# A gated attention and block-quantised feed-forward kernel: another order of loads, transposes and additions, and zero products near the end

## What was changed

It leaves the arithmetic as it is. (1) SyncE's list: the transposes of the weights and of the first x stand between the loads of x, and the last x loads between transposes of h. (2) The accumulations that add `res_mean` to x for slot 3 and later wait until `h_amax` of an earlier tile is done. (3) After the projection of tile 27 and of each of the next three tiles TensorE runs six products of zeros into a bank that nobody reads any more. (4) The lists of TensorE, ScalarE, VectorE and GpSimd are in another order. (5) The load of `bv` has a semaphore of its own, apart from `bk` and `bq`, and the count that some of ScalarE's steps wait for from VectorE's first fills is one higher.

```diff
@@ -77,8 +77,6 @@
     IDLE = 1
     BLANKS = 5
 
-    IDLE = 0
-
     Y_AFTER, Y_SPLIT = 9, 0
 
     with ExitStack() as stack:
...
@@ -275,14 +273,14 @@
 
             load_ctx(); load_bo(); load_w(0); load_square(wo_sb, Wo, wo_in); load_x(0); load_w(1); load_x(1)
             load_other_ctx(); load_w(2); load_x(6); load_square(wk_sb, Wk, wk_in); load_square(wq_sb, Wq, wq_in)
-            load_w(3); load_x(2); load_x(7); load_x(3); load_x(4); load_x(5); load_x(10); load_x(8); load_x(9)
-            load_x(11); turn_w(1); turn_w(0); turn_x(0); turn_w(2); turn_w(3); turn_x(1); turn_h(0); turn_h(1)
-            turn_h(2); store(0); turn_h(3); turn_x(2); turn_h(4); turn_x(3); turn_h(5); turn_h(6); turn_h(7)
-            turn_h(8); turn_h(9); store(1); turn_h(10); store(2); turn_h(11); turn_x(4); turn_h(12); store(3)
-            turn_h(13); turn_x(5); store(4); turn_h(14); turn_h(15); turn_h(16); turn_x(6); turn_h(17); turn_h(18)
-            turn_h(19); turn_h(20); turn_h(21); store(5); turn_h(22); store(6); store(7); turn_x(7); turn_h(23)
-            turn_h(24); turn_h(25); turn_h(26); turn_x(8); store(8); turn_h(27); turn_h(28); turn_h(29); store(9)
-            turn_h(30); store(10); turn_h(31); store(11)
+            load_w(3); load_x(2); load_x(7); turn_w(0); load_x(3); turn_w(1); load_x(4); load_x(5); turn_w(2)
+            turn_x(0); turn_w(3); turn_x(1); turn_h(0); load_x(10); turn_h(1); load_x(8); store(0); turn_x(2)
+            turn_h(2); turn_h(3); turn_h(4); load_x(9); turn_h(5); load_x(11); turn_h(6); turn_x(3); turn_h(7)
+            store(1); turn_h(8); turn_h(9); store(2); turn_x(4); turn_h(10); turn_h(11); turn_h(12); turn_h(13)
+            turn_h(14); store(3); turn_x(5); store(4); turn_h(15); turn_h(16); turn_h(17); turn_h(18); turn_x(6)
+            turn_h(19); turn_h(20); store(5); turn_h(21); store(6); store(7); turn_x(7); turn_h(22); turn_h(23)
+            turn_h(24); turn_h(25); turn_h(26); turn_x(8); turn_h(27); store(8); turn_h(28); turn_h(29); store(9)
+            turn_h(30); turn_h(31); store(10); store(11)
             for s in (NS - 2, NS - 1):
                 sp.wait_ge(stored[s % 2], 16 * of_parity(STORES, s))
@@ -373,18 +371,26 @@
                 n = SEG_TILE[g]
                 pool.wait_ge(x_in[g], 16)
                 pool.wait_ge(res_done, b + 1)
+                if s >= 3:
+
+                    pool.wait_ge(h_amax_done, FIRST_TILE[s] - 7)
                 pool.dma_start(xin[:, n:n + k, :], res_mean[:, b, None, :].broadcast_to([P, k, D]), accum_op=ALU.add)\
                     .then_inc(x1_in[g], 16)
 
-            constants(); split_biases(); add_means(1); rstd_x(0); att_rstd(0); add_bo(0); rstd_x(1); add_means(2)
-            add_means(3); att_rstd(1); att_rstd(2); add_means(5); add_means(4); add_bo(1); mean_x(2); att_rstd(3)
-            add_means(8); add_means(9); rstd_late(2); mean_x(3); rstd_late(3); add_bo(2); mean_x(4); rstd_late(4)
-            add_bo(3); mean_x(5); mean_x(6); rstd_late(5); rstd_late(6); mean_x(7); rstd_late(7); mean_x(8)
+            constants(); split_biases(); add_means(1); rstd_x(0); att_rstd(0); add_bo(0); att_rstd(1); rstd_x(1)
+            add_bo(1); add_means(2); mean_x(2); add_means(4); rstd_late(2); add_means(3); att_rstd(2); mean_x(3)
+            add_means(5); add_bo(2); rstd_late(3); mean_x(4); rstd_late(4); att_rstd(3); add_bo(3); mean_x(5)
...
+            rstd_late(5); add_means(8); mean_x(6); rstd_late(6); add_means(9); mean_x(7); rstd_late(7); mean_x(8)
             rstd_late(8)
 
         @block.tensor
         def _(pe):
             mm, tr = nc.tensor.matmul, nc.tensor.transpose
+
+            def late_products(n):
+                pe.wait_ge(pT_sb, NU * B)
+                for _ in range(n):
+                    mm(lower[:, 0, :], idle[:, 0:P], idle[:, :], start=True, stop=True)
 
             def idle_products(n):
                 pe.wait_ge(blank, 1)
@@ -567,23 +573,24 @@
                 last.then_inc(y_mm, 1)
 
             idle_products(8); turn_ctx(0); idle_products(2); mean_values(0); idle_products(3); project_mean(0)
-            turn_ctx(1); turn_ctx(2); turn_ctx(3); mean_values(1); project_mean(1); turn_rows(0); fc(0); project_q(0)
-            project_mean(2); fc(1); project_k(0); project_v(0); project_mean(3); scores(0, 0); fc(2); scores(0, 1)
-            fc(3); scores(0, 2); fc(4); scores(0, 3); scores(0, 4); proj(0); proj(1); proj(2); turn_probs(0, 0)
-            turn_probs(0, 1); proj(3); turn_probs(0, 2); turn_probs(0, 3); fc(5); turn_probs(0, 4); turn_probs(0, 5)
-            fc(6); fc(7); turn_rows(1); fc(8); project_k(1); project_q(1); fc(9); weigh_values(0); project_v(1)
-            project_attention(0); scores(1, 0); fc(10); scores(1, 1); fc(11); scores(1, 2); proj(4); scores(1, 3)
-            proj(5); scores(1, 4); fc(12); proj(6); turn_probs(1, 0); proj(7); turn_probs(1, 1); proj(8); proj(9)
-            turn_probs(1, 2); turn_probs(1, 3); proj(10); turn_probs(1, 4); fc(13); turn_probs(1, 5); turn_rows(2)
-            weigh_values(1); project_q(2); project_attention(1); proj(11); project_v(2); project_k(2); fc(14)
-            scores(2, 0); fc(15); scores(2, 1); fc(16); scores(2, 2); proj(12); scores(2, 3); proj(13); scores(2, 4)
-            fc(17); turn_probs(2, 0); turn_probs(2, 1); turn_probs(2, 2); turn_probs(2, 3); fc(18); turn_probs(2, 4)
-            proj(14); proj(15); fc(19); turn_probs(2, 5); fc(20); turn_rows(3); weigh_values(2); project_q(3)
-            project_k(3); project_attention(2); project_v(3); fc(21); scores(3, 0); proj(16); scores(3, 1); fc(22)
-            scores(3, 2); fc(23); scores(3, 3); proj(17); scores(3, 4); proj(18); proj(19); proj(20); turn_probs(3, 0)
-            proj(21); turn_probs(3, 1); turn_probs(3, 2); turn_probs(3, 3); proj(22); turn_probs(3, 4); fc(24)
-            turn_probs(3, 5); fc(25); weigh_values(3); fc(26); project_attention(3); proj(23); fc(27); proj(24)
-            fc(28); fc(29); proj(25); proj(26); fc(30); fc(31); proj(27); proj(28); proj(29); proj(30); proj(31)
+            turn_ctx(1); turn_ctx(2); turn_ctx(3); mean_values(1); turn_rows(0); project_k(0); project_mean(1)
+            project_q(0); fc(0); project_mean(2); project_v(0); project_mean(3); fc(1); scores(0, 0); fc(2)
+            scores(0, 1); fc(3); scores(0, 2); fc(4); scores(0, 3); proj(0); scores(0, 4); turn_probs(0, 0)
+            turn_probs(0, 1); proj(1); turn_probs(0, 2); fc(5); turn_probs(0, 3); fc(6); turn_probs(0, 4); proj(2)
+            fc(7); turn_probs(0, 5); turn_rows(1); fc(8); weigh_values(0); project_q(1); project_attention(0)
+            project_k(1); project_v(1); fc(9); scores(1, 0); proj(3); scores(1, 1); proj(4); scores(1, 2); proj(5)
+            scores(1, 3); scores(1, 4); proj(6); fc(10); proj(7); turn_probs(1, 0); turn_probs(1, 1); proj(8); proj(9)
+            turn_probs(1, 2); turn_probs(1, 3); fc(11); turn_probs(1, 4); fc(12); turn_probs(1, 5); turn_rows(2)
+            fc(13); weigh_values(1); project_q(2); project_attention(1); project_k(2); project_v(2); fc(14); proj(10)
+            scores(2, 0); fc(15); scores(2, 1); fc(16); scores(2, 2); proj(11); scores(2, 3); fc(17); scores(2, 4)
+            proj(12); proj(13); proj(14); turn_probs(2, 0); turn_probs(2, 1); turn_probs(2, 2); turn_probs(2, 3)
+            fc(18); turn_probs(2, 4); proj(15); fc(19); turn_probs(2, 5); turn_rows(3); fc(20); project_q(3)
+            project_k(3); weigh_values(2); project_v(3); project_attention(2); scores(3, 0); fc(21); scores(3, 1)
+            proj(16); scores(3, 2); proj(17); scores(3, 3); proj(18); scores(3, 4); fc(22); proj(19); proj(20)
+            turn_probs(3, 0); turn_probs(3, 1); proj(21); turn_probs(3, 2); turn_probs(3, 3); turn_probs(3, 4); fc(23)
+            turn_probs(3, 5); fc(24); fc(25); weigh_values(3); fc(26); project_attention(3); proj(22); fc(27)
+            proj(23); fc(28); proj(24); fc(29); proj(25); fc(30); proj(26); fc(31); proj(27); late_products(6)
+            proj(28); late_products(6); proj(29); late_products(6); proj(30); late_products(6); proj(31)
 
         @block.scalar
         def _(act):
@@ -596,10 +603,14 @@
             def load_wv():
                 act.dma_start(wv_sb[:, :, :], Wv.rearrange("(c p) n -> p c n", p=P)).then_inc(wv_in, 16)
 
+            def load_bv():
+                act.dma_start(bv_sb[:, :], bv.rearrange("(c p) -> p c", p=P), allow_slow_non_contiguous=True)\
+                    .then_inc(bv_in, 16)
+
             def load_columns():
-                for a, source in ((bv_sb, bv), (bk_sb, bk), (bq_sb, bq)):
+                for a, source in ((bk_sb, bk), (bq_sb, bq)):
                     act.dma_start(a[:, :], source.rearrange("(c p) -> p c", p=P), allow_slow_non_contiguous=True)\
-                        .then_inc(bkv_in, 16)
+                        .then_inc(bkq_in, 16)
 
             def load_rows():
```

(93 more changed lines are left out.)

57 lines of the change are left out of this document (4 added, 53 removed).

## The computation

```python
def block_quant(v, m_bits, bk):               # 32 values of the last dimension share an exponent
    vb = v.reshape(*lead, K // bk, bk)
    amax = jnp.max(jnp.abs(vb), axis=-1, keepdims=True)
    e = jnp.floor(jnp.log2(jnp.maximum(amax, tiny)))
    scale = jnp.exp2(e - m_bits)
    return (jnp.round(vb / scale) * scale).reshape(v.shape)

def attention(q, ctx):                        # 16 heads of 16, B, S, D = 4, 1024, 256; 154 context rows
    qh, kh, vh = heads(q @ Wq + bq), heads(ctx @ Wk + bk), heads(ctx @ Wv + bv)
    logits = einsum('bhqd,bhkd->bhqk', qh, kh) / sqrt(16)
    b = i >= j - 154 + 1024                   # query i sees key j: the first 870 queries see none
    attn = softmax(logits * b - 1e10 * (1 - b))
    return merge(einsum('bhqk,bhkd->bhqd', attn, vh)) @ Wo + bo

def ffn(x):
    h = gelu(block_quant(x, 3, 32) @ block_quant(w_fc, 3, 32).T + b_fc)          # 256 -> 1024
    return block_quant(h, 3, 32) @ block_quant(w_proj, 3, 32).T + b_proj         # 1024 -> 256

x = x + tanh(g_xattn[0]) * attention(layernorm(x), ctx_1024)
x = x + tanh(g_ffn[0]) * ffn(layernorm(x))
```

## The kernel as it stood

| | before |
|---|---|
| time, median of 3 (lowest to highest) | 225.94 us (220.95 to 226.37) |
| profiled execution, time / span | 221.04 us / 219.3 us |
| busy: VectorE, TensorE, ScalarE, GpSimd | 187.6, 171.1, 154.8, 42.3 us |
| VectorE busy in 0 to 20, 20 to 40, 40 to 60 us | 15.35, 15.43, 16.70 us |
| VectorE busy in 180 to 200, 200 to 219.3 us | 19.90, 10.43 us |
| granted TensorE clock in 180 to 200, 200 to 219.3 us | 0.87, 0.67 of full speed |

### Profiler output for the unedited kernel

The page is one execution under the profiler, slowest core; times in us unless marked ns, Lnnn a source line. Parts: engine busy times, 40 slices in busy tenths (PEclk is TensorE's granted clock), DMA queues, the critical chain, the costliest instruction groups (busy, mean ns, idle before and its releaser), DMA issues.

```text
span 219.3 us, 3857 instructions
## 1 busy us (share of the span) xinstructions
PE 171.1 (78%) x1237; PEld 107.8 (49%) x1237; DVE 187.6 (86%) x388; ACT 154.8 (71%) x489; POOL 42.3 (19%) x78
## 2 busy tenths in 40 slices
PE   7765544979679799998898973999997699949463
PEld 2432411844446365566584542667556456423331
DVE  7679688677987999999993799999799999999931
ACT  0313427699999999899898999987589984923000
POOL 3083157159103020200020204000430000300000
PEclk9999999999967999999999996799999999976955
DMA  2999999999960319249479002625526535058661
GB/s 53 329 338 343 290 300 194 142 159 152 181 132 12 69 21 136 58 96 161 129 121 171 0 3 50 142 49 58 90 51 144 160 79 89 11 107 204 99 144 48
DMA packets 63622, 28.03 MB, mean 128 GB/s; under 512 B 48522, under 2 KB 63346, under 8 KB 63602
## 3 DMA queue, kind: packets, MB, share of 16 engines
q1 hardware_dynamic: 58050, 23.58, 49.3%
q0 software_dynamic: 4016, 3.93, 12.3%
q10 hardware_dynamic: 1536, 0.28, 0.7%
HBM read 8.11 MB, written 4.19 MB: 56 GB/s over the span
## 4 chain that ended last, share of the span: by engine, by line
DVE 22%; issue 21%; DMA 14%; PE 14%; SPq 14%; ACT 10%; POOL 3%; POOLq 0%; DVEq 0%; ACTq 0%
DMA hqT<-hq 13%; SPq L222 7%; PE y_ps L566 5%; DVE h_amax L978 4%; DVE hq L1005 4%; ACT h L749 3%; SPq L251 3%; DVE hqi L996 3%; PE fc_ps L549 3%; ACT qdiag L678 3%; DVE neg_max L884 3%; DMA xqT<-xq 2%; PE fc_ps L547 2%; DVE probs L902 2%; DVE xqi L964 1%
## 5 line engine op out<-in xcount | busy, mean ns | idle before, releaser
L566 PE MATMUL y_ps<-wprojT,hqT 128*128 128x256 bf16 x256 | 37.9, 298 | 14.5 <-DMA hqT<-hq 14.5
L978 DVE TENSOR_REDUCE h_amax<-h 128x32 f32<-128x1024 f32 x32 | 38.9, 1214 | 12.0 <-ACT h L749 11.9
L749 ACT ACTIVATE h<-fc_ps 128x512 f32<-128x512 f32 x64 | 37.4, 629 | 11.0 <-PE fc_ps L549 10.4
L549 PE MATMUL fc_ps<-wfcT,xqT 128*128 128x512 bf16 x128 | 40.4, 398 | 0.0
L996 DVE TENSOR_TENSOR hqi<-h,h_inv 128x1024 int16<-128x1024 f32 x32 | 39.0, 1218 | 0.3
L566 PEld LDWEIGHTS y_ps<-wprojT,hqT 128*128 128x128 bf16 x256 | 26.0, 105 | 23.2 <-DMA hqT<-hq 18.3
L547 PE MATMUL fc_ps<-bias,ones_b 96*128 96x512 bf16 x64 | 25.9, 404 | 6.9 <-DMA xqT<-xq 6.1
L1005 DVE TENSOR_TENSOR hq<-hqi,h_pow 128x1024 bf16<-128x1024 int16 x32 | 21.7, 682 | 0.0
L549 PEld LDWEIGHTS fc_ps<-wfcT,xqT 128*128 128x128 bf16 x128 | 13.1, 102 | 12.7 <-issue 2.4
L739 ACT ACTIVATE xn<-xin,shift,rstd 128x256 f32<-128x256 f32 x32 | 17.0, 611 | 3.3 <-DVE shift L932 2.0
L1016 DVE SCALAR_TENSOR_TENSOR result<-y_ps,gate_y,xin 128x512 f32<-128x512 f32 x16 | 11.8, 741 | 7.9 <-PE y_ps L566 7.9
(11 more groups left out here) (138 smaller groups left out, 355.3 us busy)
## 6 DMA issues: line engine op xcount, KB each, us to landing
xin<-in_x SPq DMA_DIRECT2D x8, 256.0 KB, 10.0
xin<-in_x SPq DMA_DIRECT2D x4, 512.0 KB, 10.1
xin<-res_mean POOLq DMA_DIRECT2D x4, 512.0 KB, 7.3
out<-result SPq DMA_DIRECT2D x8, 256.0 KB, 2.3
out<-result SPq DMA_DIRECT2D x4, 512.0 KB, 3.1
wfc_raw<-in_L_ffn_w_fc SPq DMA_DIRECT2D x2, 512.0 KB, 7.5
wproj_raw<-in_L_ffn_w_proj SPq DMA_DIRECT2D x2, 512.0 KB, 8.6
xin<-gated_bo POOLq DMA_DIRECT2D x4, 256.0 KB, 5.2
```

What stands on the lines that cost most here:

```text
L549: last = mm(fc_ps[i][:, :], xqT[:, s % 2, KC * t + c, :], wfcT[:, 4 * i:4 * i + 4, c, :], start=False, stop=(c == KC - 1))
L566: last = mm(y, hqT[:, n % TBUF, c, :], wprojT[:, c, :], start=False, stop=(c == HC - 1))
L749: run(h[:, n % HBUF, i * HALF:(i + 1) * HALF].rearrange("p (n w k) -> p n k w", w=BLK, k=PAIR), fc_ps[i][:, :].rearrange("p (n k w) -> p n ...
L978: red(h_amax[:, n % HBUF, :].rearrange("p (n k) -> p n k", k=PAIR), h[:, n % HBUF, :].rearrange("p (n w k) -> p n k w", w=BLK, k=PAIR), AX ...
```

## Forecast, written ahead of the run

The prediction took VectorE, busy 86% of the 219.3 us span, as the bound. Gains of 2.5 + 1.5 + 2.2 = 6.2 us, less 1.5, took 4.7 off 221.0 us; it predicted 216.5 us, 210.5 to 223.5.

## Measured

The kernel after took 226.7 us (median of six, 225.7 to 228.44), the kernel before 224.94 us (median of six, 220.26 to 226.49). Executions of the kernel before lie near 220.5 us or near 225 us, and the ratio compares the undisturbed ones alone, so it is larger than the ratio of the medians. The profiled executions took 221.04 and 227.15 us, their spans are 219.3 and 225.4 us.

What follows compares the result with a forecast made beforehand.

Steps and rivals of the forecast that it cites:

- The transpose of the first x goes out between the loads: Start, SyncE's queue: of the 4.1 us the first quantised x waits for its transpose, some 2.5 us go.
- The first transpose of h: First projection: this transpose falls from 9.06 us towards 4.08, 5 us sooner; counted as 1.5 for VectorE's idle time.
- The last scale without the addition ahead of it: End, VectorE: the scale of tile 31 no longer waits behind the addition of tiles 28 and 29; 1.4 us go.
- Zero products: End, TensorE: zero products hold the clock up, so the last projection takes 1.05 us instead of 1.89; 0.8 us saved.
- new waits in the reordered middle: Middle of the kernel: an allowance of 1.5 us for new waits, taken off the 6.2 us of gains.
- The strongest way to slower: First gelu late on ScalarE, transposes of h behind loads; VectorE starves by 6 us, 227 us; slower overall 0.14.

## Review

### Why the prediction was wrong

The prediction was 216.5 us (its terms give 216.3), from 210.5 to 223.5, with 0.58 for faster; the kernel took 226.7 us against 224.94, and by the ratio (1.0189 to 1.0339) it is slower.

**The main cause: behind the first 75 us the new lists make ScalarE's list, with the statistics of x that it gets from GpSimd, the path that sets the end.** The prediction took VectorE as the bound and asked only which of its idle stretches would close. With the old lists up to 75 us and the new ones behind, the start was that of the kernel before to 0.1 us, and the kernel still took 226.17 us, a ratio of 1.0197 (1.0021 to 1.0372) where the whole change has 1.0264. Its span was 224.4 us; a second trace of the kernel before has 218.6 us, the changed kernel 225.4. Between the scale of tile 4 and the last quantised tile VectorE was idle 14.4 us there instead of 8.9, and busy 127.7 instead of 126.7. The chain of waits shows what moved in the changed kernel: VectorE's share fell from 22% (21% in the second trace) to 4%, ScalarE's rose from 10% (17%) to 33%, GpSimd's from 3% to 12%. That the new lists lose the time is shown by the run; by which of their steps is read from the traces, and the exponentials of the scores (9% of the chain) and the gelus (7%) are on that path beside the squares and the normalisation of x (4% each). Two things in the traces point to the statistics.

First, a slot of x is normalised later, close ahead of its use: the normalisation of slots 3 to 7 began at 71.7, 91.0, 124.0, 139.9 and 162.7 us before, and at 84.2, 99.7, 129.4, 151.6 and 168.8 us after. In slots 4 and 7 the quantised x followed its first reduction by 17.9 and 11.4 us before, by 5.9 and 6.3 us after. So little slack is left for the statistics ahead of it, and ScalarE waits 5.5 us for GpSimd's `shift`, the last of these statistics, where it waited 1.3.

Second, that trip is longer. GpSimd's three steps `ve`, `rstd` and `shift` took 9.05 us over slots 4 to 8 before and 13.2 us after. What VectorE runs beside them decides it: in the trace of the changed kernel 12 of the small steps `x_mean`, `ve` and `shift` take 0.19 to 0.28 us; the 11 others take 0.39 to 1.93 us, and each of these ends 0.05 to 0.12 us after a two-input TENSOR_TENSOR of VectorE ends. Beside reductions they are not held. The Trainium skill says on the page "SBUF — State Buffer", in the section on SBUF's two separate sides, that VectorE and GpSimd share a pair of ports, and that a VectorE instruction with two SBUF inputs and a GpSimd instruction that reads SBUF lock each other out: the one that starts first holds the pair for its whole length. The trace agrees that GpSimd is held until VectorE's instruction ends, with 11 of 11 long steps; ten of them begin while such an instruction runs, and one, the last slot's `shift`, is recorded as beginning 0.06 us ahead of it. In the trace of the kernel before only 7 of the 23 steps are long, and all 7 end so.

The last slot shows both effects by themselves. With the old lists up to 176 us and only the end new, the slot's sums began at 186.32 us, 0.6 us later than in the second trace of before, but from there to its first gelu it took 16.09 us, against 13.87. `shift` took 1.94 us there because VectorE's rounding of h ran beside it, where a reduction of h had stood; that is 1.1 of the 2.2 us. The other 1.1 us is VectorE's list: one more reduction of h (1.21 us) stands between the reduction of x and its scale; with that reduction of h put ahead, in the changed kernel, the trip was 15.1 us. Every traced kernel with the new end that leaves VectorE's steps there as they are has 16.1 us; all with the old end have 13.9 to 14.7.

That VectorE merely comes too early to these reductions was tried, by moving four of them one to three steps back: the waits went from `x_amax` to the next steps that need ScalarE, and the kernel took 227.09 us, against 226.7. What the single step of the lists between 75 and 186 us is that costs the rest was not isolated. The longer trips of slots 4 to 7 in the run with the old start make 2.3 us (9.9 against 7.6), and its last slot begins 3.25 us late; that the one makes the other is a reading of the traces.

**The new start loses time as well, and the two losses do not add up.** In the changed kernel the scale of tile 4 is ready at 78.31 us against 74.46 in the second trace of before, 3.85 us late; from there to the last quantised tile it takes 139.3 us against 135.65, 3.65 more; and the end behind it is 0.65 us shorter. That is the whole 6.85 us between the two spans, and over half of it is lost at the start, though with the old start put back the kernel still took 226.17 us, against 226.7. So the order behind 75 us is enough for most of the loss, but the traces do not show it to be the only cause. The run with the new start ahead of the old order does not settle this: it took 236.22 us, by a wait that neither kernel has. How the loss behind 75 us divides between middle and end stays open too: with only the end new the ratio was 1.0224 (1.0127 to 1.032), as large as with all lists new behind 75 us, while its trace, the shortest of six executions, is 2.6 us above the kernel before.

**The transpose of the first x goes out between the loads, 2.5 us saved: the sign was wrong.** The wait of 4.1 us did go, but its x came 3.6 us later and its turned copy landed at 38.38 instead of 35.76 us. The prediction counted the place in the queue and not what moves the transfers: a weight transpose holds the queue for 4.2 us (7.2 us when the two weight transposes alone were moved into the kernel before), the loads behind it go out later, and the accumulation that x needs takes 12.1 us instead of 9.95. With those two transposes alone moved, it took 13.6 us, the turned x landed at 38.20 us, and the span was 223.0 us, 4.4 above the second trace of before. In the changed kernel the transposes are only part of it. With SyncE's old list put back at its start, the accumulation still landed 2.2 us late, at 28.29 us: GpSimd issued it 1.0 us later, behind bias loads that stand further back in ScalarE's new list, and it took 11.1 us. That run won nothing (228.69 us), since the late weight transposes then hold the first x.

**The first transpose of h, 5 us shorter, counted as 1.5: the size was right, the gain did not come.** The 9.06 us that the prediction read there are the second tile's; the first took 6.7 us. Both fell to 3.1 us, much as was foreseen. But the first tile was quantised 2.1 us late, the second transpose was issued only at 60.84 us since VectorE's new list quantises the second tile 10 us later, and the first addition of a projection came at 65.96 instead of 61.02 us.

**The last scale without the addition ahead of it, 1.4 us: it fell.** With only the end new the last tile was ready at 213.43 us, against 210.11 in the second trace of before. Earlier additions stand ahead of it in their turn, and the last slot's 2.2 us outweigh the move.

**Zero products, 0.8 us: right in kind.** The last projection fell from 1.89 to 1.04 us. Without the products, the stretch from the last quantised tile to the end was 8.45 us, with them 7.80; 0.65 us are left of 0.85, since the last projection, behind the last zeros, starts 0.26 us after its turned h has landed, where it started 0.05 us after.

**Less 1.5 us for new waits in the reordered middle: the mis-sized term.** The prediction had no row for it. Of the 5.8 us that the run with the old start lost, after 0.65 won back by the zero products, the order behind 75 us cost about 6.5 us; behind the new start it cost 3.65. The strongest way to slower, named at 227 us, gave nearly the measured time, by way of late gelus and transposes behind loads. The first gelu did begin 6.0 us late (43.51 against 37.48 us), but the first transposes of h were not held, and with the old start, where that gelu begins at 37.43 us, most of the loss came as well. So the figure was met mostly by luck.

The gate on the accumulations did nothing to the time that could be seen: without it the kernel took 227.15 us.

### What to carry to other kernels

A change that reorders every engine's list is not priced by the idle time of the busiest engine: follow each round trip between engines (here sums, mean, squares, statistics, normalisation, quantisation, transpose) and see how much slack stands before its use in the old order and in the new. When a small GpSimd step is in such a trip, look at which VectorE instructions run beside it: a reduction let it pass in 0.2 us, a two-input instruction held it until that instruction ended, up to 1.93 us behind two in a row. And a transpose put early into a queue is also a load put late: follow the transfer that the next step waits for, not the place in the list.

### What the runs showed of the hardware that was not expected

The first two DMA transposes of the weights, issued among the loads, held SyncE's queue for 3.8 to 7.2 us each, where they held it for 4.1 and 2.9 us behind the loads. The accumulating transfer beside them took 12.1 to 13.6 us, against 9.95 in the kernel before and 11.1 us in the changed kernel with all loads first.

The second trace of before had a granted clock of half between about 11 and 38 us, and the first was at full speed there, yet the landing of the first accumulation, that of the turned x and the first quantised h agree within 0.2 us: TensorE at half clock cost next to nothing in that stretch.

VectorE's busy time rose by 2.0 us with the same 388 instructions. In both traces neighbours in its list mostly overlap by 0.08 to 0.09 us where the second does not need the first's output, and the second starts 0.03 to 0.04 us after the first's end where it does; the new list has 23 dependent neighbours, the old one 11. By an estimate from these figures, 12 more at 0.12 us, that is 1.4 of the 2.0 us.
